# A feed-forward stage whose quantized values are turned by transposing DMA transfers, with the residual copied into the accumulator bank by ScalarE and the loops written out

### What does this kernel compute?

```python
# x: 16 images, 256 tokens, 512 channels after the tokenizer; I = 2048
def _quantize_mx(x, ...):          # blocks of 32 along the last axis
    amax = max(abs(block)); scale = 2 ** (floor(log2(amax)) - emax)
    return quantize_elem(x / scale) * scale
def _mx_linear(x, w):
    return einsum('bsh,oh->bso', q_act(x), q_w(w))
def ffn(x):
    gate = _mx_linear(x, w_gate)               # 512 -> 2048
    up = _mx_linear(x, w_up)                   # 512 -> 2048
    return _mx_linear(silu(gate) * up, w_down) # 2048 -> 512
h = tokenizer(x)
h = h + attention(layernorm(h))
h = h + ffn(layernorm(h))
```

### Which lines change?

The eight TensorE transposes of a unit, their PSUM bank and ScalarE's copy of it go. In their place the SyncE queue issues one transposing DMA transfer per unit, from `zq` to `zT`, both in SBUF. The down-projection of a unit moves one unit later in TensorE's order: gates of q+2, ups of q+2, down of q-1. ScalarE copies the residual into the `acc` bank before the down-projection adds to it (the matmuls no longer start the bank afresh), and copies the finished bank to `y`; VectorE no longer adds the residual. All loops over the images are written out, and the SyncE queue's order of loads, turns and stores is set anew. One matmul per bank ahead of the stage writes `acc` once.

```diff
@@ -2044,66 +2044,96 @@
         gate = ctx.enter_context(nc.psum_tensor("ff_gate", [P, 2, 512], F32))
         up = ctx.enter_context(nc.psum_tensor("ff_up", [P, 2, 512], F32))
         acc = ctx.enter_context(nc.psum_tensor("ff_acc", [P, 2, 512], F32))
-        psz = ctx.enter_context(nc.psum_tensor("ff_psz", [P, 2, 8, P], BF16))
         h1_in = [count(f"h1_in{T}", 16) for T in range(2)]
         y_out = [count(f"y_out{T}", 16) for T in range(2)]
-        g_p, up_p, sg_r, z_r, z8_r, zq_r, zt_p, zt_r, dn_p, y_r = (count(n) for n in (
-            "g", "u", "sg_r", "z_r", "z8r", "zqr", "ztp", "ztr", "dn", "yr"))
-        s_d = nc.alloc_semaphore("ff_d")
+        g_p, up_p, sg_r, z_r, z8_r, zq_r, dn_p, y_r, res_r = (count(n) for n in (
+            "g", "u", "sg_r", "z_r", "z8r", "zqr", "dn", "yr", "res"))
+        zt_in = [count(f"zt_in{u}", 16) for u in range(2)]
+        s_d, s_bits = nc.alloc_semaphore("ff_d"), nc.alloc_semaphore("ff_bits")
         s_tick, s_tickp = (nc.alloc_semaphore(f"ff_tick{k}") for k in range(2))
         block = ctx.enter_context(nc.Block())
         NU = 4
 
         @block.sync
         def _(sp):
-            for q in (*h1_in, *y_out):
+            for q in (*h1_in, *y_out, *zt_in):
                 q.credit(sp)
-            with sp.Fori(0, BATCH) as i:
-                for T in range(2):
-                    t = i * 2 + T
-                    sp.wait_ge(y_r.sem, y_r.done(t, 2))
-                    sp.dma_start(h1[:, T], h1_s[bass.ds(t, 1)].rearrange("a p d -> (a p) d")
-                                 ).then_inc(h1_in[T].sem, 16)
-                for T in range(2):
-                    sp.wait_ge(y_r.sem, y_r.upto(i * 2 + T))
-                    sp.dma_start(out[bass.ds(i, 1), T * P:(T + 1) * P].rearrange("a p d -> (a p) d"), y[:, T]
-                                 ).then_inc(y_out[T].sem, 16)
+
+            def residual(t, T):
+                sp.wait_ge(res_r.sem, res_r.done(t, 2))
+                sp.dma_start(h1[:, T], h1_s[bass.ds(t, 1)].rearrange("a p d -> (a p) d")).then_inc(h1_in[T].sem, 16)
+
+            def store(i, T):
+                sp.wait_ge(y_r.sem, y_r.upto(i * 2 + T))
+                sp.dma_start(out[bass.ds(i, 1), T * P:(T + 1) * P].rearrange("a p d -> (a p) d"), y[:, T]
+                             ).then_inc(y_out[T].sem, 16)
+
+            def turn(i, j):
+                q, u = i * NU + j, j % 2
+                sp.wait_ge(zq_r.sem, zq_r.upto(q))
+                sp.wait_ge(dn_p.sem, dn_p.done(q, 2))
+                sp.dma_start_transpose(zT[:, u], zq[:, u]).then_inc(zt_in[u].sem, 16)
+
+            for T in range(2):
+                residual(T, T)
+            for i in range(BATCH):
+                turn(i, 0)
+                if i:
+                    store(i - 1, 1)
+                turn(i, 1)
+                if i + 1 < BATCH:
+                    residual(i * 2 + 2, 0)
+                turn(i, 2)
+                if i + 1 < BATCH:
+                    residual(i * 2 + 3, 1)
+                turn(i, 3)
+                store(i, 0)
+            store(BATCH - 1, 1)
             for q in y_out:
                 sp.wait_ge(q.sem, q.upto(BATCH - 1))
 
         @block.scalar
         def _(act):
-            sg_r.credit(act)
-            zt_r.credit(act)
-
-            def silu(q, u):
+            for q in (sg_r, y_r, res_r):
+                q.credit(act)
+            act.wait_ge(s_bits, 1)
+
+            def silu(i, j):
+                q, u = i * NU + j, j % 2
                 act.wait_ge(g_p.sem, g_p.upto(q))
                 act.wait_ge(z_r.sem, z_r.done(q, 2))
                 act.activation(sg[:, u], gate[:].rearrange("p b n -> p (b n)"), ACT.Silu).then_inc(sg_r.sem, 1)
 
-            def element(i, more):
+            def residual(i, T):
+                act.wait_ge(h1_in[T].sem, h1_in[T].upto(i))
+                act.wait_ge(y_r.sem, y_r.done(i * 2 + T, 2))
+                act.activation(acc[:, T], h1[:, T], ACT.Copy).then_inc(res_r.sem, 1)
+
+            def result(i, T):
+                t = i * 2 + T
+                act.wait_ge(dn_p.sem, dn_p.upto(t * 2 + 1))
+                act.wait_ge(y_out[T].sem, y_out[T].done(i, 1))
+                act.activation(y[:, T], acc[:, T], ACT.Copy).then_inc(y_r.sem, 1)
+
+            for T in range(2):
+                residual(0, T)
+            for i in range(BATCH):
                 for j in range(NU):
-                    q, u = i * NU + j, j % 2
-                    act.wait_ge(zt_p.sem, zt_p.upto(q))
-                    act.wait_ge(dn_p.sem, dn_p.done(q, 2))
-                    act.activation(zT[:, u], psz[:, u], ACT.Copy).then_inc(zt_r.sem, 1)
-                    if more or j < NU - 2:
-                        silu(q + 2, u)
-
-            silu(0, 0)
-            silu(1, 1)
-            with act.Fori(0, BATCH - 1) as i:
-                element(i, True)
-            element(BATCH - 1, False)
+                    silu(i, j)
+                    if i and j in (0, 2):
+                        result(i - 1, j // 2)
+                        residual(i, j // 2)
+            for T in range(2):
+                result(BATCH - 1, T)
 
         @block.gpsimd
         def _(pool):
             zq_r.credit(pool)
-            with pool.Fori(0, BATCH) as i:
+            for i in range(BATCH):
                 for j in range(NU):
                     q, u = i * NU + j, j % 2
                     pool.wait_ge(z8_r.sem, z8_r.upto(q))
-                    pool.wait_ge(zt_p.sem, zt_p.done(q, 2))
+                    pool.wait_ge(zt_in[u].sem, zt_in[u].done(i * 2 + j // 2, 1))
                     pool.sem_inc(s_tickp, 1)
                     pool.tensor_tensor(zq[:, u].rearrange("p (k s) -> p k s", s=QB),
                                        z8[:, u].rearrange("p (k s) -> p k s", s=QB),
@@ -2112,14 +2142,8 @@
 
         @block.vector
         def _(dve):
-            for q in (z_r, z8_r, y_r):
+            for q in (z_r, z8_r):
                 q.credit(dve)
-
-            def result(t, i, T):
-                dve.wait_ge(dn_p.sem, dn_p.upto(t * 2 + 1))
-                dve.wait_ge(h1_in[T].sem, h1_in[T].upto(i))
-                dve.wait_ge(y_out[T].sem, y_out[T].done(i, 1))
-                dve.tensor_tensor(y[:, T], acc[:, T], h1[:, T], ALU.add).then_inc(y_r.sem, 1)
 
             def unit(i, j, ls):
                 q, u = i * NU + j, j % 2
@@ -2137,25 +2161,22 @@
                 dve.tensor_scalar(z8[:, u], zv[:], 7.5 / 64, -7.5 / 64, ALU.min, ALU.max, saturate=False
                                   ).then_inc(z8_r.sem, 1)
 
-            def element(i, first):
+            def element(i):
                 ls = Steps(dve, s_d, NU * 6, i)
                 for j in range(NU):
                     unit(i, j, ls)
-                    if j == 1 and not first:
-                        result(i * 2 - 1, i - 1, 1)
-                    if j == 3:
-                        result(i * 2, i, 0)
                 ls.end()
 
-            element(0, True)
-            with dve.Fori(1, BATCH) as i:
-                element(i, False)
-            result(BATCH * 2 - 1, BATCH - 1, 1)
+            for i in range(BATCH):
+                element(i)
 
         @block.tensor
         def _(pe):
-            for q in (g_p, up_p, zt_p, dn_p):
+            for q in (g_p, up_p, dn_p):
                 q.credit(pe)
+            for T in range(2):
+                ins = pe.matmul(acc[:, T], K.identb[:], K.wdT[:, 0], start=True, stop=True)
+            ins.then_inc(s_bits, 1)
 
             def project(bank, wT, done, t, hf):
                 for n in range(2):
@@ -2173,40 +2194,37 @@
                 pe.wait_ge(z_r.sem, z_r.done(q, 1))
                 project(up, K.wuT, up_p, t, hf)
 
-            def transposes(q, u):
-                pe.wait_ge(zq_r.sem, zq_r.upto(q))
-                pe.wait_ge(zt_r.sem, zt_r.done(q, 2))
-                for k in range(2 * KC):
-                    ins = pe.transpose(psz[:, u, k], zq[:, u, k * P:(k + 1) * P], K.identb[:])
-                ins.then_inc(zt_p.sem, 1)
-
-            def down(q, t, T, hf, u):
-                pe.wait_ge(zt_r.sem, zt_r.upto(q))
+            def down(i, j):
+                q, u, T, hf = i * NU + j, j % 2, j // 2, j % 2
+                pe.wait_ge(zt_in[u].sem, zt_in[u].upto(i * 2 + T))
                 if hf == 0:
-                    pe.wait_ge(y_r.sem, y_r.done(t, 2))
+                    pe.wait_ge(res_r.sem, res_r.upto(i * 2 + T))
                 for k in range(2 * KC):
                     ins = pe.matmul(acc[:, T], zT[:, u, k], K.wdT[:, 2 * KC * hf + k],
-                                    start=(hf == 0 and k == 0), stop=(hf == 1 and k == 2 * KC - 1))
+                                    start=False, stop=True, skip_group_check=True)
                 ins.then_inc(dn_p.sem, 1)
 
-            def element(i, more):
+            def element(i, first=False, last=False):
                 for j in range(NU):
-                    q, u = i * NU + j, j % 2
```

(18 more changed lines are left out.)

### What did one profiled run look like?

One profiled execution on the slowest core, in us unless ns is written; L12 is line 12 of the kernel. 1 busy time (PEld: TensorE's weight loads), 2 busy tenths in 40 slices (PEclk: granted clock), 3 DMA queues, 4 the chain that ended last, 5 costly groups with the idle time before them and its releaser, 6 DMA issues. The chain is left out here.

```text
span 1857.0 us, 35063 instructions
## 1 busy us (share of the span) xinstructions
PE 1555.9 (84%) x11938; PEld 1064.3 (57%) x12036; DVE 1378.5 (74%) x2642; ACT 986.5 (53%) x2531; POOL 495.0 (27%) x359
## 2 busy tenths in 40 slices
PE   2177749999999999999587896588888599999998
PEld 2177626667667677677366784455555244454444
DVE  8999936777777777777333461489988689999997
ACT  7566427787887887887421230455554233333332
POOL 0000014454444454444200000112212123333332
PEclk8555569999999999999886657799999799999999
DMA  2022251322222222222310452454443201111111
GB/s 57 12 46 57 57 158 66 114 74 84 87 85 87 101 74 97 75 85 97 111 39 1 166 198 81 126 155 126 136 149 104 72 23 45 51 45 45 45 45 51
DMA packets 122001, 154.54 MB, mean 83 GB/s; under 512 B 52562, under 2 KB 54226, under 8 KB 121939
## 3 DMA queue, kind: packets, MB, share of 16 engines
q1 hardware_dynamic: 121938, 153.76, 25.7%
HBM read 93.95 MB, written 59.77 MB: 83 GB/s over the span
## 5 line engine op out<-in xcount | busy, mean ns | idle before, releaser
L1048 PE MATMUL al_ps<-al_w,al_xT 128*128 128x512 f32 (+2 forms) x1024 | 351.3, 497 | 0.0
L1048 PEld LDWEIGHTS al_ps<-al_w,al_xT 128*128 128x128 f32 x1024 | 192.2, 193 | 127.1 <-issue 107.3
L2089 ACT ACTIVATE ff_zT<-ff_psz 128x1024 bf16<-128x1024 bf16 x64 | 65.5, 1024 | 237.6 <-PE ff_psz L2180 237.6
L433 PE MATMUL tk_ps<-tk_w,tk_l 128*128 128x64 f32 x512 | 113.0, 422 | 92.7 <-DVE tk_w L402 54.6
L2108 POOL TENSOR_TENSOR ff_zq<-ff_z,ff_back 128x1024 bf16<-128x1024 fp8e4 x64 | 122.2, 1909 | 250.8 <-DVE ff_z L2137 250.8
L433 PEld LDWEIGHTS tk_ps<-tk_w,tk_l 128*128 128x128 f32 x512 | 110.4, 332 | 95.3 <-issue 95.3
L730 POOL TENSOR_TENSOR al_qv<-al_qv,al_qe 128x512 f32<-128x512 f32 x48 | 61.9, 1289 | 248.5 <-PE al_ps L1121 248.5
L2163 PE MATMUL ff_gate<-wgT,xqT 128*128 128x512 bf16 x496 | 121.5, 383 | 3.8 <-ACTq L107 3.0
L2188 PE MATMUL ff_acc<-wdT,ff_zT 128*128 128x512 bf16 x512 | 122.6, 383 | 2.2 <-ACT ff_zT L2089 2.2
L2163 PE MATMUL ff_up<-wuT,xqT 128*128 128x512 bf16 x481 | 120.1, 381 | 1.6
L1949 PE MATMUL ag_ps<-ag_w,ag_aT 128*128 128x512 f32 x256 | 118.4, 605 | 0.0
(11 more groups left out here) (311 smaller groups left out, 3525.4 us busy)
## 6 DMA issues: line engine op xcount, KB each, us to landing
al_hx<-h_s SPq DMA_DIRECT2D x36, 256.0 KB, 2.8
o_s<-al_o SPq DMA_DIRECT2D x32, 272.0 KB, 2.1
h_s<-tk_w SPq DMA_DIRECT2D x16, 512.0 KB, 3.8
v_s<-al_v SPq DMA_DIRECT2D x32, 256.0 KB, 2.1
k_s<-al_kT SPq DMA_DIRECT2D x32, 256.0 KB, 2.4
q_s<-al_qT SPq DMA_DIRECT2D x32, 256.0 KB, 2.6
lt_kT<-k_s SPq DMA_DIRECT2D x16, 512.0 KB, 4.9
lt_v<-v_s SPq DMA_DIRECT2D x16, 512.0 KB, 3.7
```

The lines of the kernel that those rows point to most:

```text
L433: ins = pe.matmul(o, L[:, u, 0, t], R[:, u, t], start=True, stop=True)
L1048: ins = pe.matmul(out, xT[:, T, k], w[:, k, cols], start=False, stop=True, skip_group_check=True)
```

### What were the times without the change?

| what | value |
|---|---|
| time, median of 3 runs | 1866.25 us (1866.24 to 1870.73) |
| profiled execution: time / span | 1858.75 us / 1857.0 us |
| TensorE busy in 100 us of the steady stage (1600 to 1700 us) | 99.26 us, granted clock 1.00 |
| VectorE, ScalarE, GpSimd busy in the same 100 us | 93.02, 33.65, 34.33 us |
| last matmul group and last residual addition of the stage | begin at 1851.16 and 1853.10 us |
| ScalarE's copy of the transposed bank to `zT`, 64 times | 1024 ns each |
| VectorE's residual addition into `ff_y`, 32 times | 684 ns each |

### Did it help?

Run time went down by 1.3%.

The changed kernel takes 1843.59 us (median of 4 runs, 1841.11 to 1846.26) against 1868.13 us for the kernel before in the same comparison (1866.24 to 1870.73): a ratio of 0.9867 with a 95% interval of 0.9847 to 0.9887, or 21 to 29 us less. Its profiled execution took 1841.6 us, with a span of 1839.6 us.

The account below looks back on a forecast made before the run. TensorE was taken to bound the feed-forward stage at 5.63 us per unit, then VectorE at 5.22 us: 0.41 us over about 62 units saves 25 us, less 2 to 3 us at the end, net 22 us, giving 1845 us (range 1836 to 1905 us).

Parts of the forecast that it names:

- TensorE bounds the stage with three projections of 1.73 us and 0.45 us of transposes, 5.63 us per unit.: Feed-forward stage before the change: TensorE never idle, 5.63 us per unit; the change takes 0.45 us off, leaving 5.18 us.
- VectorE, free of the addition, takes 5.22 us per unit and becomes the bound by a little.: Feed-forward stage: without the residual addition VectorE sets the pace at 5.22 us, saving 0.41 us per unit, 25 us overall.
- Both halves of the change are needed.: Feed-forward stage: the sum took 0.45 us per unit off TensorE and 0.68 us per two units off VectorE.
- The transposing transfer is quick enough.: Between 8-bit values and down-projection: about 8.1 us available, GpSimd taking 1.9 us; plain 256 KB transfers land in 2.1 to 2.7 us.
- The forecast's two limits: Transposing transfer: landing within about 6 us stalls nothing; up to about 8.5 us keeps pace with `zq` double-buffered.
- The strongest way to the other side: Transposing transfer takes 12 us, `zq`'s two buffers set 7 us per unit, about 1950 us; chance of slower overall 0.29.
- ScalarE's new copies do not matter.: Feed-forward stage: ScalarE loses a 1.02 us copy per unit and gains two half-size copies per two units, without effect.
- The end costs 2 to 3 us more.: End of the feed-forward stage: the last unit waits for a transfer in place of transposes and copy, costing 2 to 3 us.
- the addition's price: Residual addition on VectorE in the feed-forward stage: 0.68 us in every second unit.

### Why was the prediction right?

The main cause of the outcome is that the pace of the feed-forward stage's 64 units moved from TensorE's 5.61 us to VectorE's 5.22 us, which over 63 intervals is 24.9 us; the end of the stage gave 2.7 us back. The forecast was 1845 us and the measured time 1843.59 us. That the two agree to 1.4 us is in part luck: the stage is 22.5 us shorter in the two traces, the medians differ by 24.5 us, and against the median of 25 more runs of the kernel before, 1865.3 us, the difference is 21.7 us.

- *TensorE bounds the stage with three projections of 1.73 us and 0.45 us of transposes, 5.63 us per unit.* It held: in the kernel before the steady units took 5.626 us. With the residual taken off VectorE but the transposes left on TensorE the kernel took 1865.27 us, no change, and TensorE was busy for 99 of 100 us; with only the loops written out it took 1866.0 us, no change either.
- *VectorE, free of the addition, takes 5.22 us per unit and becomes the bound by a little.* It held: the pace was 5.217 us, the chain of waits runs through VectorE's operations, and VectorE's first operation of a unit waited for another engine only ahead of the first unit. TensorE was still busy for 99.44 of 100 us, as its 5.18 us is only 0.04 us less. Cutting 0.2 us from VectorE by leaving out the exponent clamp put the chain back on TensorE at 5.18 us.
- *Both halves of the change are needed.* The sum used it (5.22 us was VectorE without its addition). The transposing transfers with the addition still on VectorE gave 1859.28 us, a pace of 5.50 us: 6 us gained. The move of the addition without the transfers gave nothing. Together they gave 24.5 us (medians), since each alone runs into the other engine. The down-projection's move by one unit was not run by itself. With the transposes left on TensorE its order of work could have gained little, as TensorE was busy for 99 of 100 us; that is argued, not shown.
- *The transposing transfer is quick enough.* It landed in 3.1 us. The forecast counted 8.1 us between the 8-bit values and the down-projection, and the trace shows 8.1 us (1644.69 to 1652.83), of which GpSimd and its start take 2.1 us. Turning each unit twice, with the second transfer landing about 4.5 us after the issue of the first, left the pace at 5.217 us. The forecast's two limits, 6 us before anything stalls and 8.5 us before the pace suffers, were not reached by any run and stay estimates. The Trainium skill says on the page Advanced Engine Details and Errata, section X-Bar Transpose (TRN2), that transposing transfers on this chip "are as fast as regular DMAs". For the time to landing the trace nearly agrees: 3.1 us against 2.2 and 2.9 us of plain transfers of the same size, which go between DRAM and SBUF. For the DMA engines' own time it does not, as far as these can be compared (last section).
- *The strongest way to the other side, a transfer of 12 us that sets the pace through the two buffers of the quantized tile,* did not come about, since the longest of the 64 took 4.8 us.
- *ScalarE's new copies do not matter.* It held in the steady stage: ScalarE was busy for 30 of 100 us. At the start they cost something, once: the first SiLU comes after the load of the residual and two copies, and the first unit reached VectorE 7.5 us after the stage ahead. Before it was 7.8 us, but with only the loops written out it was 6.9 us, and with the addition back on VectorE 6.8 us.
- *The end costs 2 to 3 us more.* It measured 2.7 us, but only half for the reason given. The chain of the changed kernel's last unit:

```profile
1826.58 0.70 DVE ff_z L2161
1827.31 0.04 POOLq L2137
1827.35 0.10 issue
1827.45 1.95 POOLq L2029
1829.42 3.05 DMA ff_zT<-ff_zq
1832.46 0.05 issue
1832.51 3.38 PE ff_acc L2203 x8
1835.92 0.60 ACT ff_y L2116
```

From GpSimd's end to the last matmuls it is 3.1 us, against 1.8 us before (1849.38 to 1851.16), so the transfer costs 1.3 us. The eight matmuls took 3.38 us against 1.92 us before, which is the other 1.5 us: the granted clock from 1832.5 to 1836.0 us was 0.57 (1.2 GHz for most of it, 2.4 GHz at the end), after TensorE had stood idle for 3.3 us. The group before it came after 3.3 us of idling too and ran at a clock of 1.00. In the kernel before, and with each unit turned twice, the group of matmuls ahead of the last was the slow one (3.56 us in both), where nothing waited for it, and the last took 1.92 us at a clock of 1.00. With only the loops written out, and no transposing transfer at all, the last group was the slow one, at a clock of 0.50:

```profile
1858.04 3.61 PE ff_acc L2188 x8
```

So those 1.5 us depend on which group the lower clock falls, and a kernel without the transfer can pay them too. That the end came out at the forecast 2 to 3 us is in half luck; what decides which group is slow is not shown.

The term that was not quite right is the addition's price. At 0.68 us per two units it was read from its row; with it back on VectorE it cost 0.59 us, because the next operation starts before it ends. It did not touch the sum, which had taken VectorE's pace without the addition from two starts in the trace.

### What carries over to other kernels?

Where two engines are busy for 99 and 93 of 100 us, work has to come off both: relieving the second alone gave 0 us, the first alone 6 us, both 24.5 us. Which of the two sets the pace is read from the waits and not from the busy shares, which were 99 and 94 of 100 us after the change as well, with the other engine as the bound. An engine's free pace can be read in the trace where nothing holds it, here in the first two units of a stage, from start to start of the same operation rather than from the sum of its rows. And a slow step that starts several microseconds before it is needed (8.1 us here) can be swapped for a slower one on hardware with time to spare (the DMA engines here, 0.13 busy before), as long as the whole way, not the step, fits into the slack.

### What did the runs show of the hardware?

The stretch from 1600 to 1700 us in the kernel before, in the changed one and with each unit turned twice (busy us and instruction count of PE, PEld, DVE, ACT, POOL, then granted clock, share of the DMA engines, GB/s), one fence for each:

```profile
1600.00:1700.00 100.00, 99.26 (x558) 49.71 (x571) 93.02 (x152) 33.65 (x35) 34.33 (x18) 1.00 0.13 45
```

```profile
1600.00:1700.00 100.00, 99.44 (x452) 43.42 (x460) 93.79 (x157) 30.38 (x38) 36.26 (x19) 1.00 0.48 100
```

```profile
1600.00:1700.00 100.00, 99.44 (x452) 43.45 (x461) 93.86 (x155) 30.82 (x38) 36.54 (x20) 1.00 0.74 153
```

The plain transfers, between DRAM and SBUF, move 45 GB/s with 0.13 of the DMA engines' time, which is 346 GB/s for the whole of it. The first transposing transfer per unit adds 55 GB/s for 0.35 (157 GB/s), the second 53 GB/s for 0.26 (204 GB/s). That a second one is cheaper is not shown: in the two other kernels with one such transfer per unit it added 50 GB/s for 0.28 (179 GB/s, addition on VectorE) and 58 GB/s for 0.32 (181 GB/s, clamp left out). So a transposing transfer between two tiles in SBUF lands almost as soon as a plain one, and takes 1.7 to 2.2 times the DMA engines' time per byte. No run has a plain transfer between two tiles in SBUF, so how much of this comes from the transposing is open. By the same sum four such transfers per unit would not have fitted into 5.2 us (0.13 + 4 x 0.26 is over 1), an estimate that was not tried.

The pages count the DMA packets, in the kernel before and in the changed one:

```profile
DMA packets 122001, 154.54 MB, mean 83 GB/s; under 512 B 52562, under 2 KB 54226, under 8 KB 121939
```

```profile
DMA packets 189601, 171.55 MB, mean 93 GB/s; under 512 B 120145, under 2 KB 121809, under 8 KB 189522
```

The 64 transposing transfers add 67,600 packets, 1,056 for each 256 KB, nearly all under 512 bytes. Whether the small packets are what costs the DMA engines' time was not tested.
